# Cross attention in a post-norm decoder layer: queries by way of DRAM, transposes for the way back, another order of work

### What does this kernel compute?

```python
x = _layernorm(x + _L0_attn_ref(x, ...))      # gated linear attention, 2 heads of 64
x = _layernorm(x + _L0_xattn_ref(x, ctx, Wq, Wkv, Wc))
x = _layernorm(x + _L0_ffn_ref(x, ...))       # 16 experts, the best 4 of each token
def _L0_xattn_ref(q, kv, Wq, Wkv, Wc):        # q (32,128,128), kv (32,77,128)
    qp = einsum('bld,ed->ble', q, Wq)
    idx = argmax(einsum('bld,bmd->blm', qp, kv), axis=-1)
    mem = take_along_axis(kv, idx[..., None], axis=1)
    mk, mv = split(einsum('bld,ed->ble', mem, Wkv), 2, axis=-1)   # 8 and 8 wide
    qh = qp.reshape(b, l, 16, 8).transpose(0, 2, 1, 3)
    attn = softmax(einsum('bhld,bmd->bhlm', qh, mk) / sqrt(8))
    out = einsum('bhlm,bmd->bhld', attn, mv)                       # 16 heads
    return einsum('bld,ed->ble', out.transpose(0, 2, 1, 3).reshape(b, l, d), Wc)
```

### Which lines change?

All of it lies in the cross attention.

- Queries: one projection of 128 rows (`cwqT`, L713 after), beside the front's results in bank 0. ScalarE rounds the high half and VectorE subtracts for the low one, both 128x128, into `qhl`. SyncE writes `qhl` to a DRAM tensor `qtrip`, waits until it has landed, and reads it back with three DMAs that place the quads: high, high and low half in rows 0 to 95 of `qs`. `wqs` and the memset are gone.
- The way back: four plain transposes of `outT` into bank 1, which is free now, in place of the products with `picks`.
- Keys: ScalarE copies them as float16 into `src`, and VectorE subtracts for the low half (`key_rest`). GpSimd only spreads them.
- The mask row: one row in place of 28, so that `bd` and `qs` are read over 97 or 101 rows.
- VectorE: no separate casts of indices and slots. The reduce writes integers, the saved top values are copied once in four steps, and the copy of the row numbers goes to GpSimd (`row_numbers`).
- Every engine's `step` has another order. SyncE's part is now such a step too; VectorE's and SyncE's loops end four steps earlier.

```diff
             def fetch(b, p):
...
+            def query_out(i, c):
+                b, p = 4 * i + c, c % 4
+                sp.wait_ge(s("qlo_ready"), b + 1)
+                pause(sp)
+                free(sp, "L2_ps", NQ * (b - 3))
+                pause(sp)
+                sp.dma_start(qtrip[p].rearrange("k p t -> p k t"), qhl[p % 2][:, :, :]).then_inc(s("q_out"), 16)
+            def query_in(i, c):
+                b, p = 4 * i + c, c % 4
+                sp.wait_ge(s("q_out"), 16 * b + 16)
+                pause(sp)
+                for r, kind in enumerate((0, 0, 1)):
+                    sp.dma_start(qs[p][32 * r:32 * r + 32, :, :], qtrip[p, kind].rearrange("(j q) t -> q j t", j=NQ)).then_inc(s(f"q_in{p}"), 16)
...
+            def step(i, c):
+                if there(i, c - 5):
+                    save(i, c - 5)
+                if there(i, c + 1):
+                    query_out(i, c + 1)
+                if there(i, c + 1):
+                    query_in(i, c + 1)
+                if there(i, c + 3) and there(i, c + 7):
+                    refetch(i, c + 3)
...
+                if isinstance(i, int) and WALL_FROM <= c < FULL:
...
+                        expert_weights(n)
...
-                pool.tensor_copy(src[p % 2][0:96, :], mk[0:96, :]).then_inc(s("src_steps"), 1)
-                pool.tensor_tensor(src[p % 2][0:32, :], mk[0:32, :], src[p % 2][0:32, :], ALU.subtract).then_inc(s("src_steps"), 1)
...
             def queries(i, c):
-                b, p = 4 * i + c, c % 4
-                pe.wait_ge(s("F_ready"), b + 1)
-                free(pe, "qlo_ready", b)
-                for j in range(NQ):
-                    mm = pe.matmul(psQx[0:96, j * T:(j + 1) * T], wqs[:, j, :, :].rearrange("p r d -> p (r d)"), Fs[p][:, 0:E], start=True, stop=True)
-                mm.then_inc(s("Qx_ps"), 1)
+                b, p = 4 * i + c, c % 4
+                if there(i, c + 1):
+                    pe.wait_ge(s("klo_ready"), b + 2)
+                pe.matmul(psQx, cwqT[:, :], Fs[p][:, 0:E], start=True, stop=True).then_inc(s("Qx_ps"), 1)
...
-                pe.wait_ge(s("qlo_ready"), b + 1)
+                pe.wait_ge(s(f"q_in{p}"), 48 * (i + c // 4) + 48)
...
                 for h in range(QD):
-                    mm = pe.matmul(psD[:, c_av + h * NQ * KV:c_av + (h + 1) * NQ * KV], outT[:, h * T:(h + 1) * T], picks[:, :, :].rearrange("p j v -> p (j v)"), start=True, stop=True)
+                    mm = pe.transpose(psB[:, h * P:(h + 1) * P], outT[:, h * T:(h + 1) * T], ident[:, :])
...
+                act.activation(src[p][0:MASK, :], psF[0:MASK, c_k:c_k + C], ACT.Copy)
                 act.activation(Fs[p][:, :], psF[:, 0:FW], ACT.Copy).then_inc(s("F_ready"), 1)
...
-                dve.memset(qs[p][96:96 + QD, :, :], 0.0)
-                lo = qs[p][64:96, :, :].rearrange("p j t -> p (j t)")
-                dve.tensor_tensor(lo, psQx[64:96, :], lo, ALU.subtract).then_inc(s("qlo_ready"), 1)
+                dve.tensor_tensor(qhl[p % 2][:, 1, :], psQx, qhl[p % 2][:, 0, :], ALU.subtract).then_inc(s("qlo_ready"), 1)
```

More of the change, by code:

```diff
@@ L235, in build, with steps @@
         FIRST, FULL, REST = -3, 9, B - 3
-        def steps(eng, step, first=FIRST):
+        def steps(eng, step, rest=REST, first=FIRST):
             for c in range(first, FULL):
                 step(0, c)
-            with eng.Fori(0, (REST - FULL) // 4) as i:
+            with eng.Fori(0, (rest - FULL) // 4) as i:
                 for d in range(4):
                     step(i, FULL + d)
-            for c in range(REST, B + 5):
+            for c in range(rest, B + 5):
                 step(0, c)
@@ L774, in step @@
                 t = 4 * i + c
+                last = None
                 if there(i, c - 1):
                     maxrows(i, c - 1)
-                if there(i, c + 3):
-                    front(i, c + 3)
-                if there(i, c - 1):
-                    logits(i, c - 1, 0)
                 if there(i, c - 2):
@@ L785, in step @@
                     greatest(i, c, 0)
+                if there(i, c - 1):
+                    logits(i, c - 1, 0)
                 if there(i, c - 3):
@@ L789, in step @@
                     logits(i, c - 1, 1)
-                if there(i, c):
-                    greatest(i, c, 1)
-                last = None
                 bank_left(i, c - 1)
@@ L798, in step @@
                     last = pe.matmul(psD[:, c_s:c_s + C], Fs[p][:, 0:E], Fs[p][:, E:E + C], start=True, stop=True)
-                    queries(i, c + 2)
+                if there(i, c):
+                    greatest(i, c, 1)
+                if there(i, c - 2):
+                    last = back(i, c - 2)
+                if there(i, c + 3):
+                    front(i, c + 3)
                 if there(i, c):
@@ L803, in step @@
                     logits(i, c - 1, 2)
-                if there(i, c + 1):
-                    last = selection(i, c + 1)
+                if there(i, c - 4):
+                    route_turn(i, c - 4)
                 if there(i, c - 3):
@@ L808, in step @@
                     last = pe.matmul(psD[:, c_y2:c_y2 + E], aT[:, :], cwcT[:, :], start=True, stop=True)
-                if there(i, c - 2):
-                    last = back(i, c - 2)
+                if there(i, c - 1):
+                    logits(i, c - 1, 3)
                 if there(i, c):
                     greatest(i, c, 3)
-                if there(i, c - 4):
-                    route_turn(i, c - 4)
-                if there(i, c - 1):
-                    logits(i, c - 1, 3)
+                if there(i, c + 1):
+                    last = selection(i, c + 1)
                 if there(i, c - 5):
@@ L828, in step @@
                     pe.sem_inc(s("bank_ps"), 1)
+                if there(i, c + 2):
+                    queries(i, c + 2)
             for g in range(NG + 1):
@@ L1079, in step @@
             def step(i, c):
+                if there(i, c + 1):
+                    queries(i, c + 1)
                 if there(i, c - 1):
                     maxrows(i, c - 1)
[L1082 to L1083 removed]
+                if there(i, c - 2):
+                    values(i, c - 2)
                 if there(i, c - 1):
                     weights(i, c - 1, 0)
[L1086 to L1087 removed]
+                if there(i, c - 4):
+                    scales(i, c - 4)
                 if there(i, c - 3):
@@ L1091, in step @@
                     weights(i, c - 1, 1)
-                if there(i, c - 4):
-                    scales(i, c - 4)
-                if there(i, c + 2):
-                    queries(i, c + 2)
-                if there(i, c - 1):
-                    weights(i, c - 1, 2)
+                if there(i, c + 3):
+                    front(i, c + 3)
                 if there(i, c - 4):
@@ L1453, in step @@
                     with nc.allow_low_precision(reason="a sum of one at most"):
                         dve.tensor_reduce(chosen[:, :], onehots[:, :, :].rearrange("p k e -> p e k"), AX.X, ALU.add).then_inc(s("chosen_ready"), 1)
-                if following:
-                    maxima(i, c + 1, 2)
-                if there(i, c - 3):
-                    normal(i, c - 3)
+                if there(i, c + 4):
+                    key_rest(i, c + 4)
+                if place:
+                    dve.wait_ge(s("place_steps"), place_n + 1)
+                    with nc.allow_low_precision(reason="whole numbers below 2 to the 24"):
+                        dve.tensor_reduce(slots[place_p][:, :], slotsel[:, :, :], AX.X, ALU.add).then_inc(s("slots_ready"), 1)
@@ L1459, in step @@
                 if following:
                     maxima(i, c + 1, 3)
-                if there(i, c + 3):
-                    queries(i, c + 3)
             for g in range(NG + 1):
@@ L1513, in _ @@
                     cross_weights()
-            steps(dve, step, FIRST + 6)
+            steps(dve, step, REST - 4, FIRST + 6)
             psC = banks[0]
```

255 lines of the change are left out of this document (126 added, 129 removed).

### What does the profiler show before the change?

How to read it: one execution, slowest core, us unless ns; L and a number is a source line. 1 busy time by engine, 2 the same in 40 slices (tenths; PEclk the granted TensorE clock), 3 DMA queues, 4 the chain that set the end, 5 groups by cost and what they waited for, 6 DMA issues and landing times.

```text
span 683.2 us, 18170 instructions
## 1 busy us (share of the span) xinstructions
PE 558.6 (82%) x4542; PEld 443.6 (65%) x4542; DVE 490.5 (72%) x1706; ACT 408.7 (60%) x1092; POOL 416.1 (61%) x523
## 2 busy tenths in 40 slices
PE   4878788767799999999999771399999999997295
PEld 2555566556577777777766540388888888886284
DVE  4879799745489888888888757766665666565185
ACT  4668698524566666666665540276666666676046
POOL 2786546201116666776767677377777777777491
PEclk9889899957799999999999975599999999999598
DMA  6000010000066221121111123323333333332692
GB/s 201 17 17 17 16 41 1 15 12 17 10 197 185 61 63 51 59 61 59 59 43 43 48 63 105 77 82 93 94 99 99 99 96 99 93 100 78 211 331 93
DMA packets 65866, 54.76 MB, mean 80 GB/s; under 512 B 16764, under 2 KB 56322, under 8 KB 65568
## 3 DMA queue, kind: packets, MB, share of 16 engines
q1 hardware_dynamic: 55968, 36.86, 19.2%
q0 software_dynamic: 8704, 16.87, 7.6%
q10 hardware_dynamic: 1152, 0.53, 0.3%
HBM read 29.96 MB, written 21.11 MB: 75 GB/s over the span
## 4 chain that ended last, share of the span: by engine, by line
PE 47%; DVE 15%; DMA 13%; issue 13%; POOL 6%; ACT 4%; SPq 1%; DVEq 1%; POOLq 0%; ACTq 0%
PE bank L888 6%; DMA ys<-yout,xin 6%; DMA xin<-xs 5%; PE bank L895 5%; PE bank L726 4%; PE bank L700 4%; POOL xs L552 4%; PE bank L691 4%; PE bank L735 3%; PE bank L717 3%; PE bank L880 2%; DVE mx L1359 2%; PE bank L916 2%; PE bank L661 2%; DVE Rq L1254 2%
## 5 line engine op out<-in xcount | busy, mean ns | idle before, releaser
L571 POOL DMA_INDIRECT ys<-yout,xin x144 | 147.1, 1021 | 54.2 <-issue 37.1
L552 POOL DMA_INDIRECT xs<-xrow,slots x128 | 130.8, 1022 | 44.8 <-issue 44.2
L1157 ACT ACTIVATE hid<-bank,wcur 128x128 f32<-128x128 f32 x292 | 91.4, 364 | 40.7 <-PE bank L888 40.3
L888 PE MATMUL bank<-xinT,wcur 128*128 128x128 f32 x584 | 100.3, 295 | 0.4 <-ACT hid L1157 0.2
L1565 DVE COPY wcur<-wall 128x642 f32 x148 | 76.6, 519 | 20.9 <-DVE gates L1556 0.9
L895 PE MATMUL bank<-wcur,hid 128*128 128x128 f32 x576 | 88.3, 276 | 0.0
L1359 DVE TENSOR_REDUCE mx<-bank 128x4 f16<-128x308 f32 x128 | 60.1, 469 | 39.3 <-PE bank L700 37.9
L888 PEld LDWEIGHTS bank<-xinT,wcur 128*128 128x128 f32 x584 | 77.8, 194 | 8.0 <-issue 2.5
L1572 DVE TENSOR_TENSOR yout<-bank,wcur 128x128 f32<-128x128 f32 x144 | 42.0, 292 | 52.6 <-PE bank L895 51.2
L1059 ACT ACTIVATE Ex<-bank 77x512 f32<-77x512 f32 x128 | 75.2, 588 | 6.0 <-PE bank L717 5.6
L895 PEld LDWEIGHTS bank<-wcur,hid 128*128 128x128 f32 x576 | 76.5, 193 | 0.0
(11 more groups left out here) (218 smaller groups left out, 1288.5 us busy)
## 6 DMA issues: line engine op xcount, KB each, us to landing
xin<-xs SPq DMA_DIRECT2D x156, 64.5 KB, 1.8
yin<-ys SPq DMA_DIRECT2D x16, 512.0 KB, 10.5
ys<-yout,xin POOLq DMA_INDIRECT x144, 2.3
xTg<-xT_dram SPq DMA_DIRECT2D x8, 256.0 KB, 2.9
X<-x_dram SPq DMA_DIRECT2D x1, 2048.0 KB, 10.3
x1s<-X SPq DMA_DIRECT2D x32, 64.0 KB
X<-xrow SPq DMA_DIRECT2D x32, 64.0 KB
wall<-w_dram SPq DMA_DIRECT2D x4, 512.0 KB
```

The lines of the kernel that those rows point to most:

```text
L552: pool.indirect_dma_start(words, bass.IndirectOffsetOnAxis(ap=slots[p][:, r:r + 1], axis=0), xrow[p][:, r, 0:RW], None).then_inc(s(f"scatt ...
L571: pool.indirect_dma_start(ys, bass.IndirectOffsetOnAxis(ap=xin[p][:, :].bitcast(U32)[:, E:RW], axis=0), yout[p][:, :], None, bounds_check= ...
L888: mm = pe.matmul(psH[p % 3][:, c * P:(c + 1) * P], wcur[p % QUAD][:, c * P:(c + 1) * P], xinT[p % 4][:, :], start=True, stop=True)
L1157: act.activation(hid[p % 3][:, c, :], psH[p % 3][:, c * P:(c + 1) * P], ACT.Gelu, bias=wcur[p % QUAD][:, 2 * I + c:2 * I + c + 1]).then_in ...
```

### How long did it take before?

| | |
|---|---|
| Time, three runs | 684.59, 690.40 and 692.22 us, median 690.4 us |
| Profiled execution | 684.99 us, span 683.2 us |
| PE busy | 558.6 us (82%) |
| VectorE busy | 490.5 us (72%) |
| ScalarE busy | 408.7 us (60%) |
| GpSimd busy | 416.1 us (61%) |
| First attention | 0 to about 130 us |
| Cross attention | about 122 to 400 us |
| Experts and the last norm | from about 435 us |

### What was predicted before the run?

PE and DVE were nearly full, handing work to each other, with POOL third. Terms -21.4 (turns), +6 (weights), -4 (meeting), -2 (drain) took 684.99 to 663.6 us; adding 2.4 gave 666, range 650 to 685.

### Did it help?

The kernel now needs 4.9% less time.

| | before | after |
|---|---|---|
| Median of ten runs | 687.04 us (684.58 to 693.88) | 654.59 us (650.80 to 657.29) |
| Profiled execution | 684.99 us, span 683.2 | 653.52 us, span 651.3 |

The ratio is 0.951, with a 95% interval of 0.947 to 0.955. The starts of `bd`, one per batch, show where the span's 31.9 us went. Batch b is named b0 to b31.

What follows compares the result with a forecast made beforehand.

Steps and rivals of the forecast that it cites:

- the meeting: Where the first attention meets the cross attention: a query product of a quarter of the passes saves 4 us (1 more to 7 less).
- weights in the way: Four loop turns carrying 5.3 MB of expert weights, with the trip issued behind them: 6 us lost (0 to 15).
- the drain: The draining steps after 371.88 us: 2 us less, from three nearly full turns of 0.9, less what latency keeps.
- I keep 0.3 of that: 6.6 us: Cross attention loop turn: 0.3 of today's 0.48 above the fullest engine stays, giving 6.6 us (bounds 6.3 and 7.16).
- GpSimd's floor of 6.3: GpSimd's (POOL's) own work per loop turn falls from 6.56 to 6.3 us, becoming the new floor.
- PE's 6.2: PE's busy time per loop turn falls by 0.84, from 7.04 to 6.20 us (6.0 to 6.68 by the bounds).
- VectorE's 5.7: VectorE's (DVE's) busy time per loop turn falls from 6.66 to 5.7 us, so it stops being a limit.
- 15 if every drain lands on the trip: Upper bound of the loss where expert weights delay the trip in the loop: 15 us, against 6 taken.
- the signs of being wrong that I had named: L721 waiting for qs<-qtrip outside the weights' turns, `bd` every 7 us or more, or the clock leaving 1.00 after 190 us.
- The 5.7 us for the trip: Queries' DRAM write and read-back: some 5.7 us by the Trainium skill, 5.2 by the rows, hidden in 6.9 us of room.
- rival one: The queries' trip through DRAM binds in every turn; at 3.5 us a landing the time is 709 us; 8% chance.
- Rival three, the clock: PE waits more in each loop turn and falls to 1.2 GHz for stretches: 27 us more, 693 us; 5% chance.

Runs made afterwards that it cites:

- the last but one experiment: After with all expert weights loaded after the last trip, and PE's order at the start of a step put back to before's: 719.61 us, ratio 1.043.

### Why was the prediction right, and where it wasn't?

**The direction and the range: right.** The mechanism of the steady turn was the one forecast: fewer passes on PE and fewer operations on VectorE, the trip hidden, GpSimd as the new floor. Weights and trip are in each other's way, as forecast. None of the rivals took the whole run. Two things were missing in the sum, what the order is worth and the clock's share of the loss.

**The sum missed by 10.5 us, and that it missed by no more is luck.** From b5 to b29 I had -21.4 + 6 = -15.4 and the trace has -14.4, but its parts are off by 15.6 one way and 16.6 the other. By stretch:

| Term | forecast | measured |
|---|---|---|
| up to `bd` of b5 (the meeting) | -4 | -12.9 |
| the 24 turns to b29, weights aside | -21.4 | -37.0 |
| weights in the way | +6 | +22.6 |
| behind b29 (the drain) | -2 | -4.6 |
| sum | -21.4 | -31.9 |

The second is 24 x (7.49 - 5.95). The third is the 165.36 us from b5 to b29 less 24 x 5.95. The drain's 2.6 us beyond the forecast were not taken apart.

**The turn, "I keep 0.3 of that: 6.6 us": mis-sized.** It is 5.95. GpSimd's floor of 6.3 was the sum 6.56 - 0.6 + 0.35; the gap of 0.43 in front of the first scatter fell to 0.16, and the 0.15 of gap at the row copy doesn't exist. Nor is there a surcharge of 0.3 above the fullest engine: the 0.48 of before was a wait in the chain between PE and VectorE, not a share that any turn has to pay. PE's 6.2 measured 5.57. The two new pieces as I priced them don't explain it, as their errors cancel (transposes 0.44, not 0.60; the projection 296.25 - 295.77 = 0.48, not 0.31). The busy times of the experiments divide it otherwise: PE is busy 67.91 / 10 = 6.79 us a turn with queries and way back undone, and 86.47 / 90 x 6.24 = 6.00 with only the way back undone. So the queries took off 0.79 (forecast 0.63), the way back 0.43 (forecast 0.21), and order, keys and masks 7.04 - 6.79 = 0.25 (forecast nothing). VectorE's 5.7 measured 5.56. With 5.95 the turn lies below even my lower bound of 6.3.

**The order on PE, priced at nothing: wrong in a way the sum hides.** I named the order only for the trip's room and ScalarE's cover. The kernel with `front` and `values` put back shows 1.3 us a turn. The kernel without the trip shows the order, keys and masks at 0.18 a turn by themselves. Both are true: the parts aren't additive. In these two kernels the lighter queries pay next to nothing without the order that lets VectorE take them first, and the order next to nothing without light queries.

**Weights, "15 if every drain lands on the trip": bound too low.** I sized a drain by bytes over 384 GB/s and let each hit one turn, in turns 5 to 8. The write took 6.10 us to land, three issues held SyncE 3.97 and not 1.70, and a late trip leaves SyncE, with 0.3 to 0.5 us of slack, behind for four turns more (2.03 us of wait still at 237 us). And the stall dropped the clock to 0.76 on average from 192 to 221 us; 5.5 of the 22.6 us are PE's work at the lower level, a term that the sum didn't have. Two of the signs of being wrong that I had named thus showed in part: the clock left 1.00 after 190 us, and L721 waited for `qs<-qtrip` in turns behind the weights. My reason from the Trainium skill (DMA: Bandwidth & Descriptors, Queues, rings and completion order), that the trip waits behind the weights in its ring, isn't needed for the delay: with the weights on another queue the write took 5.84 us. A place behind them in the ring may still add to it in after.

**The meeting, "4 us less": cause wrong.** I gave it to the lighter query product. The kernel without the trip starts b4 at 172.30, earlier than after. The gain comes from what that kernel shares with after, the orders, the keys and VectorE's dropped operations. By b4 of the last but one experiment a third of it is PE's order (3.2 of 184.92 - 175.81 = 9.1); the rest was not taken apart.

**The trip: right.** Landing of the write 1.70 to 1.74 us in nearly every undisturbed turn, where I took 1.7 by the earlier trace rows; seven transfers hold SyncE 5.5 to 5.6 where I had 5.5 to 6. The 5.7 us for the trip in the prediction took 2.0 us a transfer, more than these writes need. A third leg made it bind, as rival one said.

**Rival three, the clock: nearer than it looked.** In after it took the 5.5 us named above, and one small edit away (1.76 us of the old way back in place of 1.06, both at the lower level) it cost 74 to 103 us in five runs. My reason against it, that PE's gaps are now small, doesn't hold: in that kernel's loop the records show no gap at all.

### What carries over to other kernels?

A round trip through DRAM that steady traffic hides is only as safe as its queue's slack: ask which bulk load shares its turns, whatever queue issues it, and move that load behind the last trip. A wait can cost as much again at the lower clock behind it (in the turn of 10.87 us, 2.47 of the 4.92 lost were the wait), so read the clock of each stretch before putting a loss down to the wait. Busy times add up, orders don't: where a new operation shares a bank with an old one, price the order with it. When two engines are close to full, look at what the slow clock level would make of the turn before trusting a gain at the fast one.

### What did the runs show of the hardware?

- The landing of a 64 KB write to DRAM, SBUF to semaphore and next issue, is 1.70 to 1.74 us in most undisturbed turns and 2.9 to 6.1 beside 5.3 MB of weights in four bursts, on the same queue or the other one.
- TensorE stayed at 1.2 GHz for 210 of 210 us with the records, by their modelled ends, showing it busy throughout, and fell to that level from turns with 66.52 us busy in 79. The Trainium skill (TensorE: Matmul & The Clock Gate, Part 1: The HAM clock gate) gives the lower level as that of an idle array. The stall of after agrees, with 0.00 us busy in 4 at 0.50; these stretches don't.
- Issues can hold the queue that makes them: three transfers of weights took 3.97, 3.80, 1.54 and 1.71 us in the four bursts of after and 1.70 to 1.96 in the kernel before. In the kernel without the trip the first burst, with a 1 MB transfer directly ahead of it as in after, took 3.65. The same issues held ScalarE from 185.13 to 192.95 us.
